# Feed-forward weights turned by DMA as two 16-bit planes in place of TensorE

**Profile.** How to read it: one execution, slowest core, us unless ns; L and a number is a source line. 1 busy time by engine, 2 the same in 40 slices (tenths; PEclk the granted TensorE clock), 3 DMA queues, 4 the chain that set the end, 5 groups by cost and what they waited for, 6 DMA issues and landing times.

```text
span 2108.1 us, 30784 instructions
## 1 busy us (share of the span) xinstructions
PE 2060.5 (98%) x9796; PEld 1693.5 (80%) x9796; DVE 1483.6 (70%) x2827; ACT 888.0 (42%) x1726; POOL 458.2 (22%) x371
## 2 busy tenths in 40 slices
PE   6999989999899999999999999999999999999999
PEld 5888868888688878887888888888888888888887
DVE  5777867777677877788766766666667666676664
ACT  4555545554555636664333333333333333332332
POOL 2212211122111221231122222232222222222220
PEclk9999999999999999999999999999999999999999
DMA  5111011111011021110000000000000000000002
GB/s 160 40 40 40 16 46 40 40 35 40 26 42 47 27 55 40 40 31 11 16 16 16 15 1 15 15 15 0 15 15 15 0 15 15 15 15 0 15 0 80
DMA packets 79505, 59.20 MB, mean 28 GB/s; under 512 B 14033, under 2 KB 67025, under 8 KB 79441
## 3 DMA queue, kind: packets, MB, share of 16 engines
q1 hardware_dynamic: 79440, 58.48, 9.4%
HBM read 54.27 MB, written 4.19 MB: 28 GB/s over the span
## 4 chain that ended last, share of the span: by engine, by line
PE 52%; DVE 0%; ACT 0%; issue 0%
PE bank L180 17%; PE bank L182 16%; PE bank L181 16%; PE bank L370 2%; PE bank L395 0%; DVE x L1444 0%; DVE act_buf L1430 0%; DVE inter_lo L1437 0%; ACT inter_hi L1370 0%; DVE act_buf L1427 0%
## 5 line engine op out<-in xcount | busy, mean ns | idle before, releaser
L1418 DVE SCALAR_TENSOR_TENSOR act_buf<-act_buf,bank 128x512 f32<-128x512 f32 x128 | 88.0, 687 | 294.3 <-ACT act_buf L1359 294.3
L924 ACT ACTIVATE pT_hi<-bank 128x512 fp32r<-128x512 f32 x272 | 162.5, 597 | 299.6 <-PE bank L754 295.2
L1068 DVE TENSOR_TENSOR pT_lo<-bank,pT_hi 128x512 fp32r<-128x512 f32 x272 | 187.2, 688 | 112.4 <-ACT pT_hi L924 102.5
L337 POOL TENSOR_TENSOR dq_g<-dq_g,dq_f 128x512 f32<-128x512 f32 x90 | 116.1, 1290 | 686.6 <-DVE dq_g L331 686.6
L1051 DVE TENSOR_REDUCE neg_max<-bank 128x1 f32<-128x512 f32 x272 | 186.2, 685 | 38.5 <-PE bank L182 34.3
L180 PE MATMUL bank<-wd_hi,inter_hi 128*128 128x512 f32 x512 | 209.4, 409 | 1.5 <-DVE x L1444 1.5
L900 ACT ACTIVATE prob<-bank,neg_max 128x512 f32<-128x512 f32 x272 | 186.3, 685 | 42.5 <-DVE neg_max L1051 42.3
L182 PE MATMUL bank<-wd_hi,inter_lo 128*128 128x512 f32 x512 | 200.3, 391 | 0.0
L181 PE MATMUL bank<-wd_lo,inter_hi 128*128 128x512 f32 x512 | 200.3, 391 | 0.0
L754 PE MATMUL bank<-ident,prob 128*128 128x128 f32 x1088 | 165.6, 275 | 15.9 <-DVE pT_lo L1068 15.7
L754 PEld LDWEIGHTS bank<-ident,prob 128*128 128x128 f32 x1088 | 135.8, 142 | 55.9 <-issue 22.8
(11 more groups left out here) (165 smaller groups left out, 5055.1 us busy)
## 6 DMA issues: line engine op xcount, KB each, us to landing
wq_st<-in_L_attn_Wq_dram SPq DMA_DIRECT2D x64, 256.0 KB, 3.0
wo_st<-in_L_attn_Wo_dram SPq DMA_DIRECT2D x64, 256.0 KB, 2.7
x<-in_x_dram SPq DMA_DIRECT2D x4, 1024.0 KB, 9.7
packed<-L_ffn_gate_W_packed_dram SPq DMA_DIRECT2D x16, 256.0 KB, 2.7
packed<-n_L_ffn_up_W_packed_dram SPq DMA_DIRECT2D x16, 256.0 KB, 2.9
packed<-L_ffn_down_W_packed_dram SPq DMA_DIRECT2D x16, 256.0 KB, 3.6
out_dram<-x SPq DMA_DIRECT2D x3, 1024.0 KB, 4.3
ctx_sb<-in_ctx_dram SPq DMA_DIRECT2D x4, 512.0 KB, 5.3
```

The costliest lines, as they stand in the source:

```text
L337: pool.tensor_tensor(dq[1][r], dq[1][r], dq[0][r], ALU.add).then_inc(dq_sum, 1)
L924: act.activation(pT[p][0][:, :, j * P:(j + 1) * P], ps_t[:].rearrange("p (c n) -> p c n", c=NT), ACT.Copy)\
L1068: dve.tensor_tensor(pT[p][1][:, :, j * P:(j + 1) * P], ps_t[:].rearrange("p (c n) -> p c n", c=NT), f32(pT[p][0][:, :, j * P:(j + 1) * P]) ...
L1418: dve.scalar_tensor_tensor(out=act_buf[n][:], in0=act_buf[n][:], scalar=1.0 / GELU_B, in1=product_banks(g, b, n)[0][:], op0=ALU.add, op1=A ...
```

**Starting point.**

| | before |
|---|---|
| median time | 2110.66 us |
| profiled execution, span | 2108.1 us |
| PE, PEld busy | 2060.5 us (98%), 1693.5 us (80%) |
| DVE, ACT, POOL busy | 1483.6 (70%), 888.0 (42%), 458.2 us (22%) |
| 1504 to 1571 us: PE, DVE, ACT, POOL busy | 67.00, 44.81, 21.23, 16.13 us |
| granted TensorE clock | 1.00 in that stretch |

**Computes.**

```python
def dequant_nvfp4(W_packed, scales, block=32):
    low, high = W_packed & 15, W_packed >> 4 & 15
    vals = NVFP4_LUT[jnp.stack([low, high], axis=-1).reshape(N, -1)]
    return (vals.reshape(N, K // block, block) * scales[:, :, None]).reshape(N, K)

gate = jnp.einsum('th,nh->tn', xt, Wg)          # 2048 x 512 by 4096 x 512
up = jnp.einsum('th,nh->tn', xt, Wu)
gelu = jnp.tanh(0.7978845608028654 * (gate + 0.044715 * gate ** 3)) * gate * 0.5 + gate * 0.5
out = jnp.einsum('tn,hn->th', gelu * up, Wd)
x = x + out
```

**Patch.** The four TensorE transposes of a unit of groups 1 to 15 are gone. GpSimd multiplies the scale in place; ScalarE copies the 512 32-bit values of a row as two planes of 512 16-bit halves; SyncE issues one DMA transpose of 128 x 1024 16-bit elements, in blocks of 128; GpSimd merges the two turned planes into 32-bit values; ScalarE and VectorE make the high and low part from that tile. The DMA transposes all go through SyncE's queue. The planes lie in the memory that held the codes of the unit. High and low part of a unit are made half a step later than before for a step's first unit, and in the second half of the next step for its second one.

```diff
+            def weight_in_place(pool, g, n, k):
...
+                pool.wait_ge(dq_value, START + u + 1)
...
+                pool.tensor_tensor(c, c, sc, ALU.mult).then_inc(dq_weight, 1)
+
+            def split_planes(act, g, n):
+
+                u, r = unit_index(g, n), n % 2
+                act.wait_ge(dq_weight, START + u + 1)
+                act.activation(planes[r], dq[2][r].bitcast(U16).rearrange("p (k a) -> p a k", a=2), ACT.Copy)\
+                   .then_inc(planes_made, 1)
+
+            def merge_planes(pool, g, n):
+
+                u, r = unit_index(g, n), n % 2
+                pool.wait_ge(planes_turned[r], 16 * nth_use(g, n))
+                pool.wait_ge(w_lo_made, START + u - 1)
+                hold(pool)
+                pool.tensor_copy(merged[r].bitcast(U16).rearrange("p (k a) -> p a k", a=2), turned[:, r])\
+                    .then_inc(w_merged, 1)
+
+            def merged_hi(act, sets, g, n, k):
+                act.wait_ge(w_merged, unit_index(g, n) - UNITS + 1)
...
+                act.activation(weight_place(sets, k)[0], merged[n % 2], ACT.Copy).then_inc(w_hi_made, 1)
+
+            def merged_lo(dve, sets, g, n, k):
+                dve.wait_ge(w_hi_made, unit_index(g, n) + 1)
+                hi, lo = weight_place(sets, k)
+                dve.tensor_tensor(lo, merged[n % 2], f32(hi), ALU.subtract).then_inc(w_lo_made, 1)
@@ SyncE
                     load_codes(sp, g)
+                    for n in range(UNITS):
+                        sp.wait_ge(planes_made, unit_index(g, n) - UNITS + 1)
...
+                        sp.dma_start_transpose(
+                            turned[:, n % 2].rearrange("p a (c n) -> p (a c) n", n=P),
+                            planes[n % 2].rearrange("p a k -> p (a k)")).then_inc(planes_turned[n % 2], 16)
@@ GpSimd
-                        for k in UNITS_AT[b]:
-                            unit_sum(pool, dq, g + 1, ORDER.index(k))
-                            unit_weight(pool, dq, g + 1, ORDER.index(k), k)
+                    for n in range(2):
+                        if n < len(units):
+                            unit_sum(pool, dq, g + 1, units[n])
+                        if n and len(units):
+                            merge_planes(pool, g + 1, units[0])
+                        elif not n and len(before_units):
+                            merge_planes(pool, g + 1, before_units[1])
+                        if n < len(units):
+                            weight_in_place(pool, g + 1, units[n], ORDER[units[n]])
@@ TensorE
-                    if second is not None:
-                        unit(g + 1, second)
...
-                    if first is not None:
-                        unit(g + 1, first, (b + AHEAD + 1) * NT if ln else 0)
@@ ScalarE
+                    for n in range(2):
+                        if n and len(units):
+                            split_planes(act, g + 1, units[0])
+                        elif not n and len(before_units):
+                            split_planes(act, g + 1, before_units[1])
                         if n < len(units):
...
                             unit_sign(act, dq, g + 1, units[n])
                         if more:
                             elementwise_sq(ng, nb, n)
-                        if transposed is not None:
-                            unit_hi(act, sets[1 - gp], bank_w[transposed % 2], g + 1, transposed, ORDER[transposed])
+                        if n < len(before_units):
+                            merged_hi(act, sets[1 - gp], g + 1, before_units[n], ORDER[before_units[n]])
@@ VectorE
+                            if units[n] >= 2:
+                                dve.wait_ge(planes_turned[n], 16 * nth_use(g + 1, units[n] - 2))
...
-                            unit_lo(dve, sets[1 - gp], bank_w[transposed % 2], g + 1, transposed, ORDER[transposed])
+                        if n < len(before_units):
+                            merged_lo(dve, sets[1 - gp], g + 1, before_units[n], ORDER[before_units[n]])
```

More of the change, by code:

```diff
@@ L21 @@
 I32 = mybir.dt.int32
+U16 = mybir.dt.uint16
 ACT = mybir.ActivationFunctionType
@@ L163, in decoder_layer @@
         w_mm = sem("w_mm")
+        planes_made = sem("planes_made")
+        planes_turned = [sem(f"planes_turned{n}") for n in range(2)]
+        w_merged = sem("w_merged")
         w_hi_made = sem("w_hi_made")
@@ L1206, in decoder_layer @@
             act_buf = [sb(f"act_buf{n}", [P, S]) for n in range(NCH)]
-            dq_f = sb("dq_f", [P, 2, 512])
+            dq_p = sb("dq_p", [P, 2, 2, 512], U16)
             dq_g = sb("dq_g", [P, 2, 512])
@@ L1210, in decoder_layer @@
             dq_w = sb("dq_w", [P, 2, 512])
-            dq = [[a[:, n, :] for n in range(2)] for a in (dq_f, dq_g, dq_c, dq_w)]
+            turned = sb("turned", [P, 2, 2, 512], U16)
+            planes = [dq_p[:, n] for n in range(2)]
+            dq_f = dq_p[:].rearrange("p n a k -> p n (a k)").bitcast(F32)
+            dq = [[a[:, n, :] for n in range(2)] for a in (dq_f, dq_g, dq_c)]
+            merged = [dq_w[:, n, :] for n in range(2)]
             sets = [(wg[n], wu[n], wd[n]) for n in range(2)]
@@ L1216, in decoder_layer, with nth_use @@
             bank_d = psum[4:6]
-            bank_w = psum[6:8]
+            bank_l3 = psum[6:8]
+            def nth_use(g, n):
+                return (g - 1) * (UNITS // 2) + n // 2 + 1
+            def weight_in_place(pool, g, n, k):
+                u, r = unit_index(g, n), n % 2
+                c = dq[2][r]
+                pool.wait_ge(dq_value, START + u + 1)
+                if k < 2 * NCH:
+                    sc = (gate_s, up_s)[k // NCH][:, bass.ds(g * NCH + k % NCH, 1), :]\
+                        .rearrange("p a k -> p (a k)").unsqueeze(2).to_broadcast([P, D // BLK, BLK])
+                    c = c.rearrange("p (k e) -> p k e", e=BLK)
+                else:
+                    j = k - 2 * NCH
+                    sc = down_s[:, :, bass.ds(g * (NG // BLK) + j * (P // BLK), P // BLK)]\
+                        .unsqueeze(3).to_broadcast([P, KC, P // BLK, BLK])
+                    c = c.rearrange("p (t k e) -> p t k e", t=KC, e=BLK)
+                pool.tensor_tensor(c, c, sc, ALU.mult).then_inc(dq_weight, 1)
@@ new lines, in merged_hi @@
+            def merged_hi(act, sets, g, n, k):
+                act.wait_ge(w_merged, unit_index(g, n) - UNITS + 1)
+                if n == 0 and not (isinstance(g, int) and g == 1):
+                    act.wait_ge(down_mm, START + (g - 1) * (B * NT))
+                act.activation(weight_place(sets, k)[0], merged[n % 2], ACT.Copy).then_inc(w_hi_made, 1)
[3 more added lines that the diff above has]
+                dve.tensor_tensor(lo, merged[n % 2], f32(hi), ALU.subtract).then_inc(w_lo_made, 1)
@@ L1228, in _ @@
                     load_codes(sp, g)
+                    for n in range(UNITS):
+                        sp.wait_ge(planes_made, unit_index(g, n) - UNITS + 1)
+                        hold(sp)
+                        if n >= 2:
+                            sp.wait_ge(w_merged, unit_index(g, n) - UNITS - 1)
+                            hold(sp)
+                        else:
+                            sp.wait_ge(w_lo_made, START + unit_index(g, n) - 1)
+                            hold(sp)
+                        sp.dma_start_transpose(
+                            turned[:, n % 2].rearrange("p a (c n) -> p (a c) n", n=P),
+                            planes[n % 2].rearrange("p a k -> p (a k)")).then_inc(planes_turned[n % 2], 16)
                 for b in range(B - 1):
@@ L1235, in _, with units_of @@
                 sp.wait_ge(stored, 16 * (B - 1 + NT))
[L1237 to L1246, removed]
+            def units_of(b, last_group):
+                return [] if last_group else [ORDER.index(k) for k in UNITS_AT[b]]
             def substeps(emit, engine):
@@ L1260, in decoder_layer @@
             AHEAD = 2
-            l3_bank = (bank_g[0], bank_u[0], bank_w[0], bank_w[1])
+            l3_bank = (bank_g[0], bank_u[0], bank_l3[0], bank_l3[1])
             def product_banks(g, b, n):
@@ L1271, in emit @@
                 def emit(g, gp, b, first_group, last_group):
-                    if not last_group:
-                        for k in UNITS_AT[b]:
-                            unit_sum(pool, dq, g + 1, ORDER.index(k))
-                            unit_weight(pool, dq, g + 1, ORDER.index(k), k)
+                    units, before_units = units_of(b, last_group), units_of(b - 1, last_group) if b else []
+                    for n in range(2):
[7 more added lines that the diff above has]
+                            weight_in_place(pool, g + 1, units[n], ORDER[units[n]])
                 substeps(emit, pool)
@@ L1284, in l3_tile @@
                         pe.wait_ge(l3_lo, START + b * NT + at_least_0(t - 1))
-                        pe.wait_ge(w_lo_made, START + UNITS + units_before(b - AHEAD))
                     l3_transpose(pe, b, t, bank)
[L1288 to L1293, removed]
```

(38 more changed lines are left out.)

**Outcome.** Faster: a run takes 1.7% less time than it did.

The kernel after takes 2073.37 us (median of four runs, 2072.28 to 2074.43), against 2110.15 us for four runs of the kernel before: a ratio of 0.9825, 95% interval 0.9811 to 0.9839. It is faster by 37 us; 2170 us, slower, was forecast, with a range from 2060 to 2390 us.

What follows compares the result with a forecast made beforehand. TensorE was taken to bound the feed-forward part: 45 us saved would give 2066 us, but slips in the loop through the other engines add 105 us, about 2170 us; 8 in 10 between 2060 and 2390 us.

Steps and rivals of the forecast that it cites:

- the loop weight, split, transpose and merge: GpSimd, ScalarE, DMA, GpSimd from unit to unit: claimed to outlast the 8.16 us half step, each unit slipping 1.8 us.
- the 45 us: TensorE in the feed-forward part: 0.50 us removed for each of the 90 units of groups 1 to 15.
- some 3.9 us of the half step: Time left in an 8.16 us half step for the DMA transpose, from issue to landing, beside the loop's other terms.
- The transpose lands 5.7 us after its issue: DMA transpose of a unit's planes: 1,024 packets, 64 per engine at about 40 ns, estimated to land in 5.7 us.
- the stated minimum: Least landing time of the DMA transpose: 4.7 us, with 2.6 us of packets instead of a plain load's 0.6 us.
- the forecast's own terms: Loop terms beside the transpose: weight about 1.4 us, split 1.1 us, merge 1.6 us, hand-offs 0.2 us.
- The 0.6 us taken off for the plain load: Packet time assumed within a plain 256 KB load's 2.7 us landing, replaced by 2.6 us for the transpose.
- Six slips of 1.8 us per group: Units of each group: 11 us of slip, about 7 us of it stopping TensorE, 105 us over 15 groups.
- The slack of 3.6 us: Part of a group's slip claimed hidden, as the activation's low part is ready that long before the down product.

**Why the prediction was wrong.**

The main cause of the outcome: TensorE bounds the feed-forward part, and the change gives back the 0.50 us that it spent on each unit's four transposes, while the DMA path that replaces them lands in 2.7 us, early enough that the loop weight, split, transpose and merge does not bind. Shown from both sides: with four TensorE transposes that nobody reads put back beside the DMA path, in 14 of the 15 groups, the kernel took 2109.89 us, the time before the change (2110.94 us on that chip), and with the merge moved off GpSimd it took 2065.38 us, all of the 45 us.

- **"The transposes cost TensorE 0.50 us per unit, 45 us in all; the time would be 2066 us if nothing else held."** Right, and measured: 2065.38 us with the merge on ScalarE. The half step went from 8.66 to 8.16 us there.
- **"From unit to unit there is a loop of weight, split, transpose and merge, and some 3.9 us of the half step are left for the transpose."** Right in kind. With the landing made longer by a second transpose behind the first, to 4.1 us, the kernel took 2077.44 us, 4 us more in span than with one; with a dummy transpose awaited first, two landings in a row, it took 2106.89 us, and the trace shows 22 us in which TensorE stood, waiting for banks that VectorE had not freed.
- **"The transpose lands 5.7 us after its issue, 4.7 us at the least."** This is the step that failed. It landed in 2.7 us, less than the stated minimum; with that, the forecast's own terms give a loop of 7.0 us, under the half step of 8.16 us, and 2066 us. The estimate charged each of 1,024 packets with the 40 ns that the kernel before spends on packets of 736 bytes on average (58.48 MB in 79,440). The 0.6 us taken off for the plain load is too small as well: 256 KB in such packets are 356, 22 per engine, 0.9 us. From the pages, the 95,040 packets that came with the change took 14.9% of 16 engines' 2071.1 us less 9.4% of their 2108.1 us, so 18.6 ns each, at about 250 bytes; 1,056 of them over 16 engines are 1.2 us, as long as SyncE takes to issue one transpose (1.23 us). A second transpose behind the first added about as much, 1.4 us. The Trainium skill, "Advanced Engine Details and Errata", section "X-Bar Transpose (TRN2)", says that transpose DMAs are as fast as regular ones; the trace agrees: 2.7 us for the transpose of 256 KB, and 2.7 to 3.5 us for the plain loads of 256 KB.
- **"Six slips of 1.8 us per group, 3.6 us of them hidden, 105 us in all."** This is the second term that was mis-sized. The slack of 3.6 us came out of that run, the rest was too large even for a slow transpose. With two landings in a row (5.5 us) the loop was 9.38 us, and a group lost 2.5 us, not 7: five slips of 1.22 us less 3.6 us. The merge took 1.35 us (1.6 was put down), the weight 1.1 us behind it (1.4 was put down, where the row it was read from shows 1.59 us; in those rows VectorE's low part of the activation ran beside it), and there are five gaps between six units, not six. A loop whose excess is paid six times and hidden once is sensitive to such tenths: 5.7 us of landing would by these rows (loop 9.58 us, five slips of 1.42 us less 3.6 us, 15 times, on 2066 us) have given about 2118 us, and not 2170 us. That is an estimate: the same sum gives 2104 us for the run with two landings, which took 2106.89 us.
- **Missed altogether: the merge holds up VectorE.** GpSimd's 16-bit copy and VectorE's value operation, whose two inputs are both in SBUF, ran at the same time; the latter took 1.74 us instead of 0.69 us and ended 0.50 us after the copy. This makes another loop, clamp, sum, value, weight, split, sign, the activation's square and the product behind it, low part of a weight, and back to the clamp, 8.68 us long, so that a half step with a unit was no shorter than before the change; TensorE ran on from work finished ahead and lost only 0.37 us in each of 14 groups, and 1.4 us in the first one: about 7 us. With the merge on ScalarE the value operation took 0.69 us, and the kernel 8.0 us less. The forecast had left out that these two engines can hold each other up; it cost little only because the slack hid most of it.

The gain is thus 45 us less about 7 us for the hold-up, 38 us, and 37 us were measured. The first group is where the hold-up cost most. Its squares at 1036.85 and 1105.40 us were 68.55 us apart after, and 69.93 us before: 1.4 us gained, where the later groups gain 2.6 us. With the merge on ScalarE they were 67.15 us apart, 2.8 us less than before. That group also carries the transposes of the third layer norm; why it has less slack was not tried.

**What to carry to other kernels.**

Where TensorE was busy without a gap, time taken off it came back one for one in this kernel. Expect that elsewhere only as long as each loop through the other engines, added up from one unit to the next, stays under TensorE's own time for that unit. Add up the whole loop in the engines' order of work, not only the new operations. Price a DMA by its bytes and its issue, or by a transfer of equal size in the trace, before multiplying a mean time per packet that comes from larger packets. When work is moved to GpSimd, look at which VectorE operation will run beside it: in this kernel a copy of 1.35 us made an operation of 0.69 us last 1.74 us. Look also at which of the two starts first, since the other one pays.

**What the runs showed of the hardware.**

- A DMA transpose within SBUF of 128 x 1024 16-bit elements (256 KB) lands 2.7 us after its issue, SyncE is busy 1.23 us issuing it, and a second one right behind lands 1.3 to 1.4 us after the first. No engine was seen to slow by it.
- VectorE and GpSimd hold each other up, and the one that starts second ends late. The copy first: the value operation took up to 1.76 us instead of 0.69 us, the low part of the activation up to 1.78 us instead of 0.68 us, the two of the codes, which have one input in SBUF, 1.94 us instead of 0.48 us. VectorE first: GpSimd's copy took 1.48 to 1.81 us instead of 1.35 us (the kernel with two transposes back to back), and its weight multiplication 1.44 to 1.59 us, against 1.05 to 1.17 us where the low part did not run beside it (the kernel with two landings in a row). It is not the copy alone: in the one unit with the merge on ScalarE in which the multiplication started first, the low part took 1.58 us.

```profile
1042.80 1.05 POOL L1246 TENSOR_TENSOR dq_c<-dq_c,up_s 128x512 f32<-128x512 f32 x1 [1.08 <-DVE dq_c L349]
1042.82 1.58 DVE L1496 TENSOR_TENSOR inter_lo<-act_buf,inter_hi 128x512 fp32r<-128x512 f32 x1
```

- Not held: the adds of a down product, one input of which lies in PSUM, beside the copy. The trace with two landings in a row shows them, the pair of adds at its usual 1.28 us:

```profile
1521.93 1.37 POOL L1263 COPY dq_w<-turned 128x1024 uint16<-128x1024 uint16 x1 [1.63 <-DMA turned<-dq_p]
...
1522.00 1.28 DVE L1510 TENSOR_TENSOR x<-bank,x 128x512 f32<-128x512 f32 x2
```

The Trainium skill, "GPSIMD Engine Reference", section "8. Key points", says that GpSimd shares its SBUF interfaces with VectorE, with contention for VectorE instructions that have two SBUF inputs or run in a 2-port mode. The rows agree with it: the value operation and the low part have two SBUF inputs and were held, the adds have one and were not. The codes' operations have one SBUF input and were held all the same; whether they ran in such a mode, no row here says.
